# The linear map's sum taken bank by bank, with its half chunks reordered, and most of the last pair's sum moved ahead of the scale's barrier

## The chip, the cores and the metric

One core of a Trainium2 chip runs the kernel. The metric is the device time of one execution in microseconds (us): 477.74 us is the median of three runs before the change (476.50, 477.74 and 479.29).

## The reference

The input x is 32 batches of 64 rows by 1024 columns. Cut to what the change touches:

```python
y = einsum('bct,bcd->bdt', x, weights[condition])        # one 64 x 64 matrix per batch
x = x + autocorrelation_attention(y)
output = einsum('bsi,oi->bso', x, W) + b                 # linear map, 1024 x 1024, float32
sign   = 2 * mask - 1                                    # mask: 32 x 1024 x 1024, int32
diff   = einsum('bsi,bio->bso', x, sign)                 # one 1024 x 1024 matrix of signs per batch
h2     = output + diff * coeff[:, None, None]
x_scale = abs(h2).max() / 127                            # one number over all batches
q   = clip(round(h2 / x_scale), -127, 127)               # int8
out = (q @ w_int.T).bfloat16 * (x_scale * w_scale).bfloat16 + bias
return x + out
```

The mask is 134 MB and is read once. The scale `x_scale` needs h2 of all batches, so the last product (`q @ w_int.T`) can only begin when the last batch's h2 is known: this is the barrier of the title.

## The kernel before, in words

It is written in raw Bass: each engine has its own program, and every order is written out by hand with semaphores.

**Pairs and steps.** Two batches (128 rows) make a pair; there are 16 pairs, 0 to 15 (`LAST`). The main loop runs over pairs `p` and 16 steps `s`. At step `s` of pair `p`, PE multiplies chunk `t = 16p + s` of signs (128 x 1024, in `ring`) in `difference` (L375): steps 0 to 7 are the pair's first batch, 8 to 15 its second, into the two-bank tiles `dif0` and `dif1`.

**The mask.** SP's queue loads two chunks at a time, 1 MB, into a ring of 12 chunks (`load_mask`, L235). A load waits until PE has used the chunks whose place it takes (`sign_used`). ACT (L538) or DVE (L782) turns each chunk from int32 into signs two steps ahead in their programs; DVE does six of sixteen. ACT's queue loads x and stores x1 to a scratch buffer, 512 KB each per pair.

**The linear map.** `linear(p, h)` (L392 to L394) does the map in 16 halves per pair, three matmuls each, into the tile `lin` of two banks: half `h` is input chunk `k = h // 2` into bank `i = h % 2`. Halves 0 to 10 of a pair run at its steps 5 to 15, halves 11 to 15 at steps 0 to 3 of the next pair. When all 16 are done (`lin_mm`), DVE adds both banks at once to the pair's h2 (`add_linear`, L796, semaphore `h2_sb`). Half 0 of the next pair writes the same banks, so it waits for that add.

**The difference's part.** ACT scales one half of `dif` into h2t (`scaled_other_part`, L544), DVE adds the other (`both_parts`, L789).

**Pair 14 and 15.** Pair 14's map ends within its own steps. Pair 15's runs at its steps 4 to 14. At step 0 of pair 15, ACT and DVE first finish pair 14's sum (L544, L789, L796), and only then convert chunks.

**After the last chunk.** PE runs 12 matmuls on nothing that is needed (`keep_warm`, L307); ACT and DVE make the last batch's part and add `lin` (L622, L871, L874); PE transposes the whole pair (L468); DVE adds the bias, takes the maxima (L801, L878) and their maximum (L883). POOL reduces it over partitions, DVE makes the scale (L886 to L903), ACT and DVE round and convert the first pair (L632, L913, L916), while PE runs 32 more of the matmuls that nothing needs. Then PE does the last product, pair by pair (L480, L488).

Of the kernel before, what the change touches and what calls it, by code (L numbers as in the profile page):

```python
# [6 lines left out]
F32 = mybir.dt.float32  # L7
# [9 lines left out]
P = 128  # L17
# [25 lines left out]

DVE_STEPS = (1, 3, 4, 12, 13, 15)
# [26 lines left out]
def act_signs(t):  # L71
    return sum(not by_dve(u) for u in range(t + 1))

# [5 lines left out]
def adaln_attn_ffn(nc, x_in, itok, coeff, mask, cond_w, w2t, b2, wqt, w_scale, bias, t_fwd, t_inv, t_eye, out):  # L79
# [5 lines left out]
    with ExitStack() as ctx:  # L85
# [55 lines left out]
        amax_cols = sb("amax_cols", [P, PAIRS + 1], F32)  # L141
# [7 lines left out]
        fwd_in = over("h2t", "fwd_in", [P, 2 * QT], F32, 15 * 4 * L)  # L149
# [10 lines left out]
        scaled = over("ring", "scaled", [P, 2, L], BF16, 2 * 4 * L)  # L160
        back = over("w_hi", "back", [P, PAIRS, L], F32)
# [23 lines left out]
        def x1_of(pair):  # L185
# [17 lines left out]
        sign_used, lin_first, lin_mm = map(sem, ["sign_used", "lin_first", "lin_mm"])  # L203
        mm_done, last_mm = sem("mm_done"), sem("last_mm")
# [4 lines left out]
        last_part_sb, wq_act, first_rnd, rnd_sb, acc_sb, last_acc = map(  # L209
            sem, ["last_part_sb", "wq_act", "first_rnd", "rnd_sb", "acc_sb", "last_acc"])  # L210
# [9 lines left out]
        last_sum_sb, last_h2_sb, wq_dve, amax_row_sb, sc_sb, scales = map(  # L220
            sem, ["last_sum_sb", "last_h2_sb", "wq_dve", "amax_row_sb", "sc_sb", "scales"])
# [4 lines left out]
        pool_const, table_sb, amax_all_sb = map(sem, ["pool_const", "table_sb", "amax_all_sb"])  # L226
# [4 lines left out]
        def _(sp):  # L231
# [56 lines left out]
            sp.wait_ge(lin_mm, PAIRS)  # L288
# [15 lines left out]
        def _(pe):  # L304
# [49 lines left out]
            def transpose_h2(o, half, bank):  # L354
                pe.wait_ge(h2_sb, o + 1)
# [23 lines left out]
            def linear(p, h):  # L379
                k, i = h // 2, h % 2  # L380
                if h == 0:
                    wait(pe, h2_sb, p)
# [12 lines left out]
                if h == 7:  # L395
                    mm.then_inc(lin_first, 1)
                if h == 15:
                    mm.then_inc(lin_mm, 1)

            def halves_at(p, s):  # L400
                if p == LAST:
                    return {4: [0], 5: [1, 2], 6: [3], 7: [4, 5], 8: [6], 9: [7, 8], 10: [9], 11: [10, 11], 12: [12],
                            13: [13, 14], 14: [15]}.get(s, [])
                if p == LAST - 1:
                    return {5: [0, 1], 6: [2], 7: [3, 4], 8: [5], 9: [6, 7], 10: [8], 11: [9, 10], 12: [11],
                            13: [12, 13], 14: [14], 15: [15]}.get(s, [])
                return [s - 5] if s >= 5 else []

            def linear_at(p, s):
                if s < 4 and 0 < p < LAST:  # L410
                    for h in ([11], [12], [13], [14, 15])[s]:
                        linear(p - 1, h)
                for h in halves_at(p, s):
                    linear(p, h)
# [48 lines left out]
            pe.wait_ge(ht_sb, 2 * LAST)  # L463
            for half in range(2):
                pe.wait_ge(last_h2_sb, half + 1)
                for c in range(4):
                    k = 4 * half + c
                    mm = pe.transpose(quarters(half)[:, c, :], h2t[:, LAST, k, :], eye[:])  # L468
                mm.then_inc(ht_mm, 1)
            keep_warm(32, dif[0][:, 0, :], table)  # L470

            pe.wait_ge(wq_dve, 5)
            pe.wait_ge(wq_act, 3)
# [22 lines left out]
        def _(act):  # L496
# [88 lines left out]
            for p in range(PAIRS):  # L585
                o, n, m = p - 1, p + 1, p + 2
                for s in range(STEPS):
                    if s == 0 and o >= 0:
                        scaled_other_part(2 * p - 1)
                    if s == 1:  # L590
# [3 lines left out]
                    if s == 4:  # L594
# [15 lines left out]
                    convert(STEPS * p + s + LEAD)  # L610
                    if s == 9:
# [3 lines left out]
                    if p == LAST and s in (11, 12, 13):  # L615
                        act.wait_ge(sign_used, CHUNKS - STEPS + 8)
                        integer_weights({11: 5, 12: 6, 13: 7}[s])

            act.wait_ge(sign_used, CHUNKS)
            act.wait_ge(ht_mm, 2 * LAST)  # L620
            for i in range(2):
                nc.scalar.activation(h2_of(LAST)[C:P, i * HALF:(i + 1) * HALF], dif[1][0:C, i, :], ACT.Copy,  # L622
                                     scale=coef[0:C, B - 1:B]).then_inc(last_part_sb, 1)
# [29 lines left out]
        def _(dve):  # L653
# [150 lines left out]
            def abs_max(o):  # L804
                dve.wait_ge(ht_sb, 2 * o + 2)
                nc.vector.tensor_reduce(amax_cols[:, o:o + 1], h2t[:, o].rearrange("p k r -> p (k r)"), AX.X,
                                        ALU.max, apply_absolute_value=True).then_inc(amax_sb, 1)

# [21 lines left out]
            dve.wait_ge(const_in, 32)  # L830

            for p in range(PAIRS):
                o, n, m = p - 1, p + 1, p + 2
                for s in range(STEPS):
                    if p == 0 and s == 5:
                        add_bias(0)
                    if s == 0 and o >= 0:
                        both_parts(2 * p - 1)
                    if s == (0 if p == LAST else 4) and o >= 0:
                        add_linear(o)  # L840
                    convert(STEPS * p + s + LEAD)
# [159 lines left out]
```

## Time and profile before

| what | value |
|---|---|
| three runs: median, lowest, highest | 477.74, 476.50, 479.29 us |
| the profiled execution: its own time | 476.04 us |
| its span, first to last instruction | 474.2 us |
| busy: PE, DVE, ACT | 453.2, 310.0, 311.9 us |
| mean granted TensorE clock | 0.991 |
| HBM read and written | 156.85 and 15.73 MB |

The span is 1.8 us shorter than the profiled execution's own time. An engine's busy time is an average over stages with different limits: the main loop up to about 403 us, the barrier up to about 414 us, and the last product. "Idle before" in a row is the time in which the engine waited just ahead of the instruction, with what ended the wait.

### The profile page before, as it was taken

Reading aid. Unit: us, or ns where it says so; the run is one execution under the profiler, and the core shown is the slowest. Engines: PE = TensorE matmul, PEld = TensorE weight load, DVE = VectorE, ACT = ScalarE, POOL = GpSimd, SP = SyncE. Lnnn points to the kernel's source line nnn. Section 1 sums busy time; section 2 is a strip of 40 time slices with the busy share of each in tenths; the row PEclk is TensorE's granted clock in tenths of the full one; section 3 lists DMA queues with packets and bytes.
Section 4 is the critical chain, followed back from the end, with each engine's and each line's share of the span. In section 5 each row is a group of like instructions: output and inputs, shape, how many; then the busy total and the mean of one; then the engine's idle time right before and its main releaser. Section 6 shows DMA issues by size and latency. Waiting matters only on the chain.

```text
span 474.2 us, 5886 instructions
## 1 busy us (share of the span) xinstructions
PE 453.2 (96%) x2080; PEld 318.0 (67%) x2088; DVE 310.0 (65%) x449; ACT 311.9 (66%) x384; POOL 2.8 (1%) x12
## 2 busy tenths in 40 slices
PE   6978999999999999999999999999999989999996
PEld 2446686868686868677777777777777868444442
DVE  1477666667575757584848475757575755778885
ACT  1578767676767676767676768585858474355662
POOL 2000000000000000000000000000000000000000
PEclk9979999999999999999999999999999999999999
DMA  8999999999999999999999999999999991983334
GB/s 308 360 413 417 423 415 422 414 423 413 420 415 407 416 414 418 388 420 377 420 395 420 366 417 411 416 396 424 380 424 363 336 364 51 347 362 135 161 148 179
DMA packets 32266, 173.06 MB, mean 365 GB/s; under 512 B 6242, under 2 KB 6370, under 8 KB 15842
## 3 DMA queue, kind: packets, MB, share of 16 engines
q1 hardware_dynamic: 27474, 156.27, 81.6%
q10 hardware_dynamic: 4752, 16.32, 8.9%
q8 instruction: 17, 0.28, 0.2%
q14 instruction: 23, 0.19, 0.1%
HBM read 156.85 MB, written 15.73 MB: 364 GB/s over the span
## 4 chain that ended last, share of the span: by engine, by line
PE 84%; DVE 6%; DMA 4%; SPq 2%; ACT 2%; issue 1%; DVEq 0%
PE dif L375 21%; PE lin L392 13%; PE lin L393 12%; PE lin L394 12%; PE dif L488 5%; PE ab L316 5%; DMA w_raw<-in_w2t 4%; DVE h2t L796 4%; PE ab L358 3%; PE ab L351 3%; PE lin L488 3%; PE ab L488 3%; PE dif L307 1%; ACT ring L538 1%; PE dif L480 1%
## 5 line engine op out<-in xcount | busy, mean ns | idle before, releaser
L538 ACT ACTIVATE ring<-ring_i 128x1024 fp32r<-128x1024 int32 x160 | 162.9, 1052 | 39.2 <-DMA ring_i<-in_mask 38.0
L375 PE MATMUL dif<-ring,xs 128*128 128x512 f32 x512 | 174.5, 423 | 5.5 <-ACT ring L538 2.4
L375 PEld LDWEIGHTS dif<-ring,xs 128*128 128x128 f32 x512 | 90.3, 191 | 31.6 <-ACT ring L538 8.5
L392 PE MATMUL lin<-w_hi,xw 128*128 128x512 f32 x256 | 102.1, 399 | 2.5 <-DVE h2t L796 2.5
L393 PE MATMUL lin<-w_lo,xw 128*128 128x512 f32 x256 | 100.6, 393 | 0.0
L394 PE MATMUL lin<-w_hi,xs 128*128 128x512 f32 x256 | 100.0, 391 | 0.0
L782 DVE TENSOR_SCALAR ring<-ring_i 128x1024 fp32r<-128x1024 int32 x96 | 64.3, 684 | 6.4 <-DMA ring_i<-in_mask 6.0
L392 PEld LDWEIGHTS lin<-w_hi,xw 128*128 128x128 f32 x256 | 48.2, 188 | 18.8 <-DVE h2t L796 8.6
L394 PEld LDWEIGHTS lin<-w_hi,xs 128*128 128x128 f32 x256 | 48.2, 188 | 10.9
L393 PEld LDWEIGHTS lin<-w_lo,xw 128*128 128x128 f32 x256 | 48.2, 188 | 10.5
L789 DVE SCALAR_TENSOR_TENSOR h2t<-dif,coef,h2t 64x1024 f32<-64x1024 f32 x31 | 39.7, 1279 | 2.6 <-ACT h2t L544 1.9
L544 ACT ACTIVATE h2t<-dif,coef 64x1024 f32<-64x1024 f32 x31 | 34.5, 1113 | 4.9 <-PE dif L375 4.2
L796 DVE TENSOR_TENSOR h2t<-lin,h2t 128x1024 f32<-128x1024 f32 x15 | 18.4, 1225 | 27.1 <-PE lin L394 27.0
L532 ACT ACTIVATE xw<-xs 128x512 fp32r<-128x512 f32 x32 | 19.9, 622 | 21.2 <-PE lin L394 21.2
L669 DVE TENSOR_REDUCE other<-ab 128x1 f32<-128x256 f32 x16 | 6.8, 424 | 35.0 <-PE ab L337 35.0
L316 PE MATMUL ab<-x,cond 128*128 128x512 f32 x56 | 26.4, 593 | 3.1 <-DMA cond<-in_cond_w 3.1
L801 DVE TENSOR_TENSOR h2t<-ab,bias 128x512 f32<-128x512 f32 x32 | 22.0, 686 | 8.9 <-PE ab L358 5.7
L500 ACT ACTIVATE y<-ab 128x1024 f32<-128x1024 f32 x14 | 14.4, 1028 | 19.0 <-PE ab L316 19.0
L662 DVE TENSOR_TENSOR odd<-y 128x512 f32<-128x512 f32 x15 | 10.4, 694 | 24.6 <-ACT y L500 24.6
L759 DVE TENSOR_TENSOR x<-x,y 128x1024 f32<-128x1024 f32 x15 | 18.4, 1226 | 12.2 <-DVE flag L753 11.0
L521 ACT ACTIVATE xs<-ab 128x512 fp32r<-128x512 f32 x32 | 17.4, 597 | 11.9 <-PE ab L351 11.9
L632 ACT ACTIVATE rnd<-h2t,magic,inv_scale 128x1024 f32<-128x1024 f32 (+1 forms) x17 | 19.9, 1181 | 7.1 <-DVE inv_scale L899 7.1
(105 smaller groups left out, 435.5 us busy)
## 6 DMA issues: line engine op xcount, KB each, us to landing
ring_i<-in_mask SPq DMA_DIRECT2D x128, 1024.0 KB, 12.2
x<-in_x ACTq DMA_DIRECT2D x15, 512.0 KB, 7.9
back<-x_scratch SPq DMA_DIRECT2D x14, 512.0 KB, 10.9
out<-back SPq DMA_DIRECT2D x14, 512.0 KB, 2.6
x_scratch<-x ACTq DMA_DIRECT2D x13, 512.0 KB, 7.6
w_raw<-in_w2t SPq DMA_DIRECT2D x8, 512.0 KB, 15.3
w_words<-in_wqt SPq DMA_DIRECT2D x2, 512.0 KB, 7.8
cond<-in_cond_w SPq DMA_DIRECT2D x32, 16.0 KB, 10.8
```

Source lines behind the costliest of these rows:

```text
L316: mm = pe.matmul(dst[:, i, :], cond[m % 2][:], x_of(m)[:, i * HALF:(i + 1) * HALF], start=True, stop=True)
L375: mm = pe.matmul(dif[par][:, i, :], lhs, ring[:, t % R, i * HALF:(i + 1) * HALF], start=(c == 0), stop=(c == KC - 1))
L392: pe.matmul(lin[:, i, :], xw[:, k, :], w_hi[:, k, cols], start=(k == 0), stop=False)
L393: pe.matmul(lin[:, i, :], xw[:, k, :], w_lo[:, k, cols], start=False, stop=False)
L394: mm = pe.matmul(lin[:, i, :], lo, w_hi[:, k, cols], start=False, stop=(k == KC - 1))
L488: mm = pe.matmul(dst[:, i, :], q8[:, b, k, :], w_bf(k)[:, i * HALF:(i + 1) * HALF], start=(k == 0), stop=(k == KC - 1))
L538: nc.scalar.activation(ring[:, t % R, :], ring_i[:, t % R, :], ACT.Copy, scale=2.0, bias=-1.0)\
L544: nc.scalar.activation(h2_of(b // 2)[r, :].rearrange("p (n c) -> p n c", n=2), dif[b % 2][other_rows], ACT.Copy, scale=coef[other_rows, b: ...
L782: nc.vector.tensor_scalar(ring[:, t % R, :], ring_i[:, t % R, :], 2.0, -1.0, ALU.mult, ALU.add)\
L789: nc.vector.scalar_tensor_tensor(out=part, in0=dif[b % 2][r], scalar=coef[r, b:b + 1], in1=part, op0=ALU.mult, op1=ALU.add).then_inc(s_sb, 1)
L796: nc.vector.tensor_tensor(rows, lin[:], rows, ALU.add).then_inc(h2_sb, 1)
L801: nc.vector.tensor_tensor(h2t[:, o, ks, :], quarters(bank), bias2[:, ks].unsqueeze(2).broadcast_to([P, 4, P]), ALU.add).then_inc(ht_sb, 1)
```

## The change

1. In `linear`, half `h` takes its chunk and bank from a table: the first bank is complete after half 12 instead of half 14. DVE adds the two banks apart (`add_linear(o, 0)` at step 2 and `add_linear(o, 1)` at step 4), and the next pair's map waits for each bank's add where it first writes that bank.
2. In pair 15 the map runs at steps 1 to 11, bank by bank, its first bank in `ab`. At its start ACT and DVE convert before they finish pair 14's sum. DVE adds the map to pair 15's h2 at steps 11 and 12 (with POOL's zeros in the rows of the last batch), and PE transposes it at step 13.
3. After the last chunk, ACT and DVE copy the last batch's `dif` out, one bank each; eight matmuls by `both_rows` (the identity's two halves added, times the last coefficient) transpose, add and scale it at once; DVE adds that to 64 columns of h2t and takes the maxima of those.
4. Of the eight conversions of the int8 weights, DVE does three instead of five and ACT five instead of three, two of them after the last chunk. The matmuls on nothing are 2 and 20 instead of 12 and 32.

```diff
+HALVES = ((0, 0), (1, 0), (0, 1), (1, 1), (2, 0), (2, 1), (3, 0), (3, 1),
+          (4, 0), (4, 1), (5, 0), (6, 0), (7, 0), (5, 1), (6, 1), (7, 1))
+LOW_DONE = HALVES.index((7, 0))
...
+LAST_HALVES = {1: (0,), 2: (1,), 3: (2, 3), 4: (4,), 5: (5, 6), 6: (7,), 7: (8, 9), 8: (10,), 9: (11, 12), 10: (13,),
+               11: (14, 15)}
...
             def linear(p, h):
-                k, i = h // 2, h % 2
-                if h == 0:
-                    wait(pe, h2_sb, p)
+                k, i = HALVES[h]
+                if k == 0:
+                    wait(pe, h2_sb, 2 * p - 1 + i)
...
+            def last_linear(h):
+                i, k = h // KC, h % KC
...
+                dst = (ab[:, 0, :], lin[:, 1, :])[i]
...
+                    if s == 13 and p == LAST:
+                        pe.wait_ge(before_last_sb, 2)
+                        pe.wait_ge(ht_sb, 2 * LAST)
+                        for half in range(2):
+                            for c in range(4):
+                                mm = pe.transpose(quarters(half)[:, c, :], h2t[:, LAST, 4 * half + c, :], eye[:])
+                            mm.then_inc(ht_mm, 1)
...
-            keep_warm(12, dif[0][:, 0, :], table)
...
-            keep_warm(32, dif[0][:, 0, :], table)
...
+            keep_warm(2, dif[0][:, 0, :], table)
+            pe.wait_ge(rows_sb, 2)
+            for half, there in enumerate([last_dif0_sb, last_dif1_sb]):
+                pe.wait_ge(there, 1)
+                for k in range(4 * half, 4 * half + 4):
+                    mm = pe.matmul(lin[:, half, (k % 4) * C:(k % 4 + 1) * C], last_dif[:, k * P:(k + 1) * P],
+                                   both_rows[:], start=True, stop=True)
+                mm.then_inc(last_t, 1)
+            keep_warm(20, dif[0][:, 0, :], table)
...
-            def add_linear(o):
+            def add_linear(o, i):
                 dve.wait_ge(s_sb, 2 * o + 2)
-                dve.wait_ge(lin_mm, o + 1)
-                rows = h2_of(o).rearrange("p (n c) -> p n c", n=2)
-                nc.vector.tensor_tensor(rows, lin[:], rows, ALU.add).then_inc(h2_sb, 1)
+                dve.wait_ge((lin_low, lin_mm)[i], o + 1)
+                cols = slice(i * HALF, (i + 1) * HALF)
+                nc.vector.tensor_tensor(h2_of(o)[:, cols], lin[:, i, :], h2_of(o)[:, cols], ALU.add).then_inc(h2_sb, 1)
...
-            sp.wait_ge(lin_mm, PAIRS)
+            sp.wait_ge(last_lin, 2)
             sp.wait_ge(x1_stored[0], 16 * (X1_KEPT // 2))
```

In the last lines SP's loads of the stored x1 start when pair 15's map is done, three steps earlier than before.

DVE's program at the start of a middle pair (`ring` are the conversions, `h2t<-lin,h2t` the add of the linear map). Before:

```order
L789 SCALAR_TENSOR_TENSOR h2t<-dif,coef,h2t 64x1024
L782 TENSOR_SCALAR ring<-ring_i 128x1024 x2
L796 TENSOR_TENSOR h2t<-lin,h2t 128x1024
L782 TENSOR_SCALAR ring<-ring_i 128x1024
L669 TENSOR_REDUCE other<-ab 128x1
```

and now:

```order
L833 SCALAR_TENSOR_TENSOR h2t<-dif,coef,h2t 64x1024
L826 TENSOR_SCALAR ring<-ring_i 128x1024
L840 TENSOR_TENSOR h2t<-lin,h2t 128x512
L826 TENSOR_SCALAR ring<-ring_i 128x1024 x2
L840 TENSOR_TENSOR h2t<-lin,h2t 128x512
```

The add is two; the first stands one conversion earlier, the second one conversion later than the whole add did.

DVE's program from the last conversions of pair 14 to the first weights in pair 15 (`w_bf` are the int8 weights made bf16). Before:

```order
L777 TENSOR_TENSOR x<-x,bias_row 128x1024
L782 TENSOR_SCALAR ring<-ring_i 128x1024
L789 SCALAR_TENSOR_TENSOR h2t<-dif,coef,h2t 64x1024
L796 TENSOR_TENSOR h2t<-lin,h2t 128x1024
L782 TENSOR_SCALAR ring<-ring_i 128x1024 x3
L816 CAST w_bf_a<-w_words_69 128x1024 x2
```

and now:

```order
L821 TENSOR_TENSOR x<-x,bias_row 128x1024
L826 TENSOR_SCALAR ring<-ring_i 128x1024 x2
L833 SCALAR_TENSOR_TENSOR h2t<-dif,coef,h2t 64x1024
L840 TENSOR_TENSOR h2t<-lin,h2t 128x512 x2
L826 TENSOR_SCALAR ring<-ring_i 128x1024 x2
L873 CAST w_bf_a<-w_words_69 128x1024 x2
```

One of the three conversions now stands ahead of the sum of pair 14.

PE's program from pair 15's last chunks to the last product (`eye,h2t` is the transpose, `inv` the matmuls on nothing). Before, from the last chunk:

```order
L375 MATMUL dif<-ring,xs 128x512 x2
L307 MATMUL dif<-inv 128x512 x12
L468 MATMUL ab<-eye,h2t 128x128 x8
L307 MATMUL dif<-inv 128x512 x32
L480 MATMUL dif<-w_bf_a,q_74 128x512 x8
```

and now, from two chunks before the last:

```order
L399 MATMUL dif<-ring,xs 128x512 x4
L497 MATMUL ab<-eye,h2t 128x128 x8
L399 MATMUL dif<-ring,xs 128x512 x4
L331 MATMUL dif<-inv 128x512 x2
L507 MATMUL lin<-both_rows,last_dif 128x64 x8
L331 MATMUL dif<-inv 128x512 x20
L520 MATMUL dif<-w_bf_a,q_74 128x512 x8
```

The eight transposes went ahead of the last two chunks, and eight matmuls of 64 columns stand where they were.

## Rows read from the trace of the kernel before

**Rows 1.** The page: its first line and the granted clock in 40 slices of the span.

```profile
span 474.2 us, 5886 instructions
...
PEclk9979999999999999999999999999999999999999
```

**Rows 2.** Windows: busy time by engine, granted clock, DMA share, GB/s; start-up and one pair.

```profile
25.50:32.30 6.80, 5.73 (x17) 3.85 (x18) 6.13 (x7) 4.62 (x7) 0.00 (x0) 0.50 1.02 416
...
221.29:244.76 23.47, 23.29 (x111) 17.66 (x109) 15.38 (x23) 16.70 (x22) 0.00 (x0) 1.00 1.01 411
```

**Rows 3.** Timeline of PE in pair 8: start, duration, line, operation, tiles, idle before.

```profile
219.08 0.71 PE L375 MATMUL dif<-ring,xs 128*128 128x512 f32 x2
...
219.63 0.40 PE L392 MATMUL lin<-w_hi,xw 128*128 128x512 f32 x1
...
219.86 0.39 PE L393 MATMUL lin<-w_lo,xw 128*128 128x512 f32 x1
...
221.67 0.71 PE L375 MATMUL dif<-ring,xs 128*128 128x512 f32 x2
...
222.56 0.50 PE L392 MATMUL lin<-w_hi,xw 128*128 128x512 f32 x1 [0.18 <-DVE h2t L796]
...
222.90 0.40 PE L393 MATMUL lin<-w_lo,xw 128*128 128x512 f32 x1
```

**Rows 4.** Waits: who waited for whom, total us, times, longest us.

```profile
PEld lin L392 <- DVE h2t L796: 8.6, 14, 0.6
```

**Rows 5.** Timeline of ACT: conversions that waited for the mask, four of 34.

```profile
47.73 1.06 ACT L538 ACTIVATE ring<-ring_i 128x1024 fp32r<-128x1024 int32 x1 [2.05 <-DMA ring_i<-in_mask]
...
235.90 1.06 ACT L538 ACTIVATE ring<-ring_i 128x1024 fp32r<-128x1024 int32 x1 [2.51 <-DMA ring_i<-in_mask]
...
247.12 2.01 ACT L538 ACTIVATE ring<-ring_i 128x1024 fp32r<-128x1024 int32 x2 [0.43 <-DMA ring_i<-in_mask]
...
258.44 1.06 ACT L538 ACTIVATE ring<-ring_i 128x1024 fp32r<-128x1024 int32 x1 [1.58 <-DMA ring_i<-in_mask]
```

**Rows 6.** Timeline of PE's weight loads: chunk 152, the first that 247.12 converts.

```profile
249.57 0.41 PEld L375 LDWEIGHTS dif<-ring,xs 128*128 128x128 f32 x2
```

**Rows 7.** Mask loads (L235) from issue to landing, in 57 to 80, 221 to 245, 362 to 386 us.

```profile
DMA to landing us min/median/max: 10.9/12.2/13.1
...
DMA to landing us min/median/max: 11.4/12.6/13.5
...
DMA to landing us min/median/max: 6.7/7.3/9.1
```

**Rows 8.** Timeline of the first chunks of pair 15: PE's weight loads and DVE.

```profile
381.12 0.87 PEld L375 LDWEIGHTS dif<-ring,xs 128*128 128x128 f32 x4
...
382.00 1.29 DVE L789 SCALAR_TENSOR_TENSOR h2t<-dif,coef,h2t 64x1024 f32<-64x1024 f32 x1 [1.89 <-ACT h2t L544]
...
385.21 0.77 PEld L375 LDWEIGHTS dif<-ring,xs 128*128 128x128 f32 x4 [1.81 <-DVE ring L782]
```

**Rows 9.** Timeline after the last chunk, all engines.

```profile
403.28 1.25 ACT L622 ACTIVATE h2t<-dif,coef 64x512 f32<-64x512 f32 x2 [6.31 <-PE dif L375]
...
407.61 7.07 PE L307 MATMUL dif<-inv 128*128 128x512 bf16 x31
...
409.74 0.17 DVE L883 TENSOR_REDUCE amax<-amax_cols 128x1 f32<-128x17 f32 x1
...
413.00 0.43 DVE L916 TENSOR_SCALAR q<-rnd 128x512 bf16<-128x512 f32 x1
...
414.30 1.61 PEld L480 LDWEIGHTS dif<-w_bf_a,q 128*128 128x128 bf16 x8
```

**Rows 10.** Groups of instructions: operation, shape, count, busy us, mean ns, idle before.

```profile
L316 PE MATMUL ab<-x,cond 128*128 128x512 f32 x56 | 26.4, 593 | 3.1 <-DMA cond<-in_cond_w 3.1
...
L669 DVE TENSOR_REDUCE other<-ab 128x1 f32<-128x256 f32 x16 | 6.8, 424 | 35.0 <-PE ab L337 35.0
...
L553 ACT ACTIVATE w_bf_b<-w_words 128x1024 bf16<-128x1024 int8 x3 | 2.9, 1040 | 0.0
...
L351 PEld LDWEIGHTS ab<-eye,x_pair 128*128 128x128 f32 x8 | 1.1, 206 | 0.1
```

More of the change, by code:

```diff
@@ L72, in act_signs, with linear_halves @@
     return sum(not by_dve(u) for u in range(t + 1))
+def linear_halves(p, s):
+    if p == LAST - 1 and s >= 5:
+        return [(p, h) for h in ((0, 1), (2,), (3, 4), (5,), (6, 7), (8,), (9, 10), (11,), (12, 13), (14,), (15,))[s - 5]]
+    if s >= 5:
+        return [(p, s - 5)]
+    if s < 4 and p > 0:
+        return [(p - 1, h) for h in ((11,), (12,), (13,), (14, 15))[s]]
+    return []
+LAST_HALVES = {1: (0,), 2: (1,), 3: (2, 3), 4: (4,), 5: (5, 6), 6: (7,), 7: (8, 9), 8: (10,), 9: (11, 12), 10: (13,),
+               11: (14, 15)}
 def rows_of(b):
@@ L160, in adaln_attn_ffn @@
         scaled = over("ring", "scaled", [P, 2, L], BF16, 2 * 4 * L)
+        last_dif = over("ring", "last_dif", [P, L], F32, (W1_SLOT + 1) * 4 * L)
         back = over("w_hi", "back", [P, PAIRS, L], F32)
@@ L396, in linear, with linear_at @@
                     mm.then_inc(lin_first, 1)
+                if h == LOW_DONE:
+                    mm.then_inc(lin_low, 1)
                 if h == 15:
                     mm.then_inc(lin_mm, 1)
-            def halves_at(p, s):
-                if p == LAST:
[L402 to L414, printed above, removed]
+            def last_linear(h):
+                i, k = h // KC, h % KC
+                if h == 0 or h == KC // 2:
+                    pe.wait_ge(xw_sb, 2 * LAST + h // 4 + 1)
+                if h == KC:
+                    pe.wait_ge(h2_sb, 2 * LAST)
+                dst = (ab[:, 0, :], lin[:, 1, :])[i]
+                lo = xs[LAST % 2][:, k, 1:3, :].rearrange("p a r -> p (a r)")
+                cols = slice(i * HALF, (i + 1) * HALF)
+                pe.matmul(dst, xw[:, k, :], w_hi[:, k, cols], start=(k == 0), stop=False)
+                pe.matmul(dst, xw[:, k, :], w_lo[:, k, cols], start=False, stop=False)
+                mm = pe.matmul(dst, lo, w_hi[:, k, cols], start=False, stop=(k == KC - 1))
+                if k == KC - 1:
+                    mm.then_inc(last_lin, 1)
+            def linear_at(p, s):
+                if p == LAST:
+                    for h in LAST_HALVES.get(s, ()):
+                        last_linear(h)
+                else:
+                    for pair, h in linear_halves(p, s):
+                        linear(pair, h)
             pe.wait_ge(warm_sb, 1)
@@ L610, in _ @@
                     convert(STEPS * p + s + LEAD)
+                    if s == 0 and p == LAST:
+                        side_by_side(p, 0)
+                        scaled_other_part(2 * p - 1)
+                    if s == 2 and p == LAST:
+                        side_by_side(p, 1)
                     if s == 9:
@@ L614, in _ @@
                         weights_high({2: 3, 3: 4, 4: 5, 6: 6, 8: 7}[s])
-                    if p == LAST and s in (11, 12, 13):
+                    if p == LAST and s in (12, 13, 14):
                         act.wait_ge(sign_used, CHUNKS - STEPS + 8)
-                        integer_weights({11: 5, 12: 6, 13: 7}[s])
+                        integer_weights(s - 9)
             act.wait_ge(sign_used, CHUNKS)
[L620 to L623, printed above, removed]
+            nc.scalar.activation(last_dif[:, 0:HALF], dif[1][:, 0, :], ACT.Copy).then_inc(last_dif0_sb, 1)
+            integer_weights(6)
+            integer_weights(7)
             act.wait_ge(scales, 1)
@@ L861, in _ @@
                         folds(m)
[L862 to L874 removed]
+                    if p == LAST and s in (5, 6, 8):
+                        integer_weights({5: 0, 6: 1, 8: 2}[s])
@@ L882, in _ @@
-            dve.wait_ge(amax_sb, PAIRS + 1)
+            dve.wait_ge(ht_sb, 2 * LAST + 2)
+            abs_max_of(h2t[:, LAST, :, 0:C], LAST)
+            dve.wait_ge(sign_used, CHUNKS)
+            nc.vector.tensor_copy(last_dif[:, HALF:L], dif[1][:, 1, :]).then_inc(last_dif1_sb, 1)
+            for half in range(2):
+                ks = slice(4 * half, 4 * half + 4)
+                dve.wait_ge(last_t, half + 1)
+                nc.vector.tensor_tensor(h2t[:, LAST, ks, C:P],
+                                        lin[:, half, 0:4 * C].rearrange("p (k r) -> p k r", k=4),
+                                        h2t[:, LAST, ks, C:P], ALU.add)\
+                    .then_inc(ht_sb, 1)
@@ L883, in _ @@
+            for half in range(2):
+                dve.wait_ge(ht_sb, 2 * LAST + half + 3)
+                abs_max_of(h2t[:, LAST, 4 * half:4 * half + 4, C:P], PAIRS + half)
+            dve.wait_ge(amax_sb, PAIRS + 2)
             nc.vector.tensor_reduce(amax[:], amax_cols[:], AX.X, ALU.max).then_inc(amax_row_sb, 1)
```

84 lines of the change are left out of this document (43 added, 41 removed).

## The prediction

> **What bounds the kernel now.** I read the page first. Its clock slices stand at 9 nearly throughout [rows 1], so from there on a duration from one place holds in another; the exception is the start-up, where a window of 6.80 us has a granted clock of 0.50, the 1.2 GHz level [rows 2]. The windows came next: in a pair of the middle, 23.47 us long, PE is busy for 23.29, POOL not at all, DVE for 15.38 and ACT for 16.70; but the DMA share is 1.01 in the same window [rows 2]. So two things can each set the period of a pair, PE and the mask's transfers, and the question for every microsecond that PE is given is whether the mask comes as much earlier.
>
> The waits name the stall that the split add goes for: PE's weight loads for `lin` waited for DVE's add of the linear map, 8.6 us in all [rows 4]. The timelines of ACT and PE then tell how near the mask is to being late [rows 5 to 7]. Last, the two places with waits outside the steady pairs: the first chunks of pair 15 [rows 8] and the barrier [rows 9].
>
> **Steady pairs.** PE's timeline has the same step with and without the stall. Without it, the chunk at 219.08 is followed by its linear map at 219.63, 0.55 later, and that by the next matmul 0.23 later. At the stall it is 221.67 to 222.56, 0.89, and then 0.34 [rows 3]. The difference is 0.34 + 0.11 = 0.45 us a pair. The add of each bank now stands at least a step ahead of the half that needs it, so the stall goes whole; over the 14 waits [rows 4] that is 6.4 us (0.455 each before rounding), if nothing else is late. DVE's two adds cost more together than the one did, by some 0.15 us, and it has 8 us idle in a pair [rows 2]. DVE now waits twice for PE; behind the second wait stand conversions of chunks that PE reaches two to three steps of 1.5 us later, so 0.7 us of adding is covered.
>
> Something else is late next: the mask. Of ACT's 34 conversions that waited for it I take the one at the same place in two pairs, eight pairs apart. It began at 47.73 and at 235.90: 188.17 / 8 = 23.52 us a pair, no shorter than PE's 23.47, and its wait grew from 2.05 to 2.51 [rows 5]. A load took 12.2 us from issue to landing at the beginning, 12.6 in the middle; at the end, where no x is loaded any more, 7.3 [rows 7]. Were the queue merely kept waiting by PE, the landing times would not have stayed this long. I read this as transfers that are at their own limit through most of the loop. After 250 they catch up: the conversion at 258.44 is only 22.54 after the one at 235.90 [rows 5]. What PE can win before that is the slack of the tightest chunk. The conversions at 247.12 began on landing; the first of them, chunk 152, was there at about 247.12 + 1.06 + 0.06 = 248.24 and PE loaded it at 249.57 [rows 5, 6]: 1.3 to 1.4 us. Afterwards two pairs or so at 0.46 add 0.9 to 1.0. I take 1.4 + 1.0 = **2.4 us**, between 0 (the mask gives nothing) and 6.4 (it gives all).
>
> A rule speaks for the upper end. The Trainium skill, "DMA: Bandwidth & Descriptors", section "Where 436 GB/s comes from", puts the ceiling of the ports at 435.2 GB/s, and that of HBM transfers of one core at about 358. The second does not hold here: the window shows 411. By the first, the pair's 411 GB/s x 23.47 us = 9.65 MB would pass in an estimated 22.2 us, and the saving on PE would be nearly whole; no run here shows 435, and the landing times above do not look like a queue with 1.3 us to spare.
>
> **Start of pair 15.** The first four chunks start at 381.12 (two are in that row) and the last at 385.21, 4.09 us for three chunks which by themselves are 0.45 to 0.47 apart (the row of four loads: 0.87 for two chunks). About 2.7 of the 4.09 is waiting, because the sum of pair 14 (1.29 + 1.23 us on DVE) stands ahead of the conversion [rows 8]. Now a conversion goes first, and pair 15's map begins at step 1, so PE has work while DVE sums. Against that stand the eight transposes that are now ahead of the last two chunks: 1.1 us [rows 10]. They were after the last chunk before, where the next term counts their absence. 2.7 - 1.1 = 1.6; I take **1.5 us**, between 1.0 (a remainder of the wait stays) and 1.6. The loads of x1 on SP's queue start three steps earlier, when the mask is all loaded: nothing.
>
> **The barrier.** Before, from the last `dif` (403.28, ACT's start) to the first load of the last product (414.30) is 11.02 us; the maximum's row is at 409.74, 6.46 after; the first half of q was there at 413.43, 3.69 after that, and PE was 0.87 later still since its 31 recorded matmuls on nothing ran from 407.61 for 7.07 us [rows 9]. Now: a copy of a bank, 0.67 (ACT's two pieces of 512 took 1.25 together [rows 9]); DVE copies the other beside it, and is at most 0.6 later because it has just taken pair 15's other maxima. Eight matmuls of 64 columns in float32: the trace has none. The nearest below are transposes with weights of the same size, 1.1 for eight; the farthest above the 56 records of float32 by 512 columns at 593 ns, two records a matmul: 26.4 / 28 = 0.94 of busy time each, 7.5 for eight [rows 10]. With an eighth of those columns the transposes are much nearer; I double them for the two passes: 2.2. Then the last half's add and maximum, 256 columns each, 0.42 as the reduction of that shape [rows 10]: 0.84. Five hand-overs between engines at 0.12: 0.6. The maximum's row starts at 0.67 + 2.2 + 0.84 + 0.6 = 4.3, and 3.69 later q is there: 8.0. Twenty matmuls on nothing at 7.07 / 31 = 0.23 take 4.6 from about 3.1 on, so they are done at 7.7 and keep nobody waiting; with 0.2 for the hand-over PE starts 8.2 after the last `dif`. 11.02 - 8.2 = **2.8 us**; with the transposes' price undoubled 3.9, with 7.5 it is -2.5. ACT's two late conversions of weights, 1.04 each [rows 10], end at 0.67 + 2.1 = 2.8, long before the scale at about 7. DVE's two small instructions at the start cost at most 0.3 and lie beside waits for loads; POOL's zeros lie in its idle time [rows 2].
>
> **Sum.** 2.4 + 1.5 + 2.8 = 6.7. The profiled execution took 476.04, so 469.3; the median stands 1.70 above it, hence **471.0**. What a measurement of this kernel can tell from no change is about 0.5%, 2.4 us: faster is below 475.35, slower above 480.1.
>
> **The rivals.**
> Mask limits, as forecast: 471.0, chance 0.52.
> *PE's saving comes whole.* 6.4 + 1.5 + 2.8 = 10.7: 467.0. For it: PE's busy share of 23.29 in 23.47, and the catching up after 250. Against it: the landings that are 23.52 apart and their 12 us. 0.20.
> *Little is gained.* The mask, already slipping 0.05 a pair, gives 0.4, and the small float32 matmuls cost in the middle of their bounds, 4.9 instead of 2.2, so that the barrier gains 0.1: 0.4 + 1.5 + 0.1 = 2.0, so 475.7. For it: no row has these matmuls; against: their 64 columns. 0.21. This one lies on the border of no change.
> *Slower: the transfers suffer.* PE asks for loads earlier, more of them are under way together, and landings come farther apart instead of equally. It decides from +0.44 us a pair: 13 pairs x 0.44 = 5.7, less the slack of 1.4, eats the 4.3 of the other two terms. At +0.7 it is 9.1 - 1.4 - 4.3 = 3.4 slower, 481.1. For it: the wait that already grew by 0.46 in eight pairs; against: a load is issued only when its place in the ring is free, so no more are under way than before. 0.07.
> That the split does not remove the stall is possible only if DVE reaches the first add late; it has 8 us in a pair to spare, and the case would give the 4.3 of the rest, inside the range.
> Fewer matmuls on nothing might let the clock fall in the barrier to the level seen in the start-up [rows 2], with 0.8 us of PE idle between; half the clock over a stretch as long as that, 6.8 us, costs 3.4. I give it no case of its own, and let the range take it.
>
> **How the numbers follow.** Range 466.0 to 476.0: below, the full saving with the lower price of the small matmuls; above, the border of the third case. Faster: the first two cases and four tenths of the third, 0.52 + 0.20 + 0.08 = 0.80; no change the rest of the third, 0.13; slower 0.07.
>
> **What would show it.** In the waits, the row of `lin` for DVE's add is gone. Right: pairs stay near 23.4 for the first half of the loop and PE now waits for conversions, ACT for the mask, landings still 12 us or more; after 250 pairs shrink to 23.0. If pairs are 23.0 from the start, the second case is right and my reading of the landings wrong. Pair 15 starts without the wait of 1.81; the maximum's row comes 4 to 5 us after the last `dif`, the last product 8 after it, at clock 1.00. If the eight small matmuls take over 4 us, or the clock after the barrier is 0.5, the third term is wrong.

## The result and the profile after

| what | before | changed |
|---|---|---|
| median of 6 runs each | 477.37 us | 470.84 us |
| lowest and highest | 476.50, 479.29 us | 470.25, 471.80 us |
| profiled execution: its own time | 476.04 us | 470.83 us |
| its span | 474.2 us | 469.0 us |

The ratio is 0.9862 with a 95% interval of 0.9840 to 0.9883: 6.5 us faster, against 6.7 forecast, and 470.84 against 471.0. The kernel is faster by more than 0.5%.

A sum that comes out right can hide terms that do not. So the two profiled executions are cut at the same four places: the start of pair 1, the start of pair 15, the last chunk's end and the start of the last product. First the changed kernel's page, its median issue-to-landing time of the mask in us being the last column of the third line:

```profile
span 469.0 us, 5906 instructions
...
PEclk9979999999999999999999999999999999999999
...
ring_i<-in_mask SPq DMA_DIRECT2D x128, 1024.0 KB, 13.5
```

and the same line of the kernel before:

```profile
ring_i<-in_mask SPq DMA_DIRECT2D x128, 1024.0 KB, 12.2
```

The clock is at its upper level as before [rows 1]. Mask loads took longer to land, not shorter. The timeline of the changed kernel at the cuts, PE's weight loads, then the tail on all engines (start, duration, line, operation, tiles, idle before):

```profile
51.96 0.41 PEld L399 LDWEIGHTS dif<-ring,xs 128*128 128x128 f32 x2
...
381.09 0.87 PEld L399 LDWEIGHTS dif<-ring,xs 128*128 128x128 f32 x4
...
382.68 0.41 PEld L399 LDWEIGHTS dif<-ring,xs 128*128 128x128 f32 x2
...
399.55 0.86 PEld L497 LDWEIGHTS ab<-eye,h2t 128*128 128x128 f32 x8 [0.30 <-DVE h2t L863]
...
401.61 0.60 ACT L665 ACTIVATE last_dif<-dif 128x512 f32<-128x512 f32 x1 [3.28 <-PE dif L399]
...
402.35 1.97 PE L507 MATMUL lin<-both_rows,last_dif 128*128 128x64 f32 x16 [0.33 <-ACT last_dif L665]
...
405.47 0.17 DVE L951 TENSOR_REDUCE amax<-amax_cols 128x1 f32<-128x18 f32 x1
...
408.74 0.43 DVE L984 TENSOR_SCALAR q<-rnd 128x512 bf16<-128x512 f32 x1
...
409.28 1.42 PEld L520 LDWEIGHTS dif<-w_bf_a,q 128*128 128x128 bf16 x8 [1.14 <-issue]
```

In the kernel before, pair 1 began here:

```profile
50.78 0.41 PEld L375 LDWEIGHTS dif<-ring,xs 128*128 128x128 f32 x2
```

With [rows 8] and [rows 9] for the other cuts of before, the stages are:

| stage | before | changed | difference |
|---|---|---|---|
| start to pair 1 | 50.78 | 51.96 | +1.18 |
| pairs 1 to 14 | 381.12 - 50.78 = 330.34 | 381.09 - 51.96 = 329.13 | -1.21 |
| pair 15, to ACT's first piece of the last `dif` | 403.28 - 381.12 = 22.16 | 401.61 - 381.09 = 20.52 | -1.64 |
| barrier, to the first load of the last product | 414.30 - 403.28 = 11.02 | 409.28 - 401.61 = 7.67 | -3.35 |
| last product and the end | 474.2 - 414.3 = 59.9 | 469.0 - 409.28 = 59.7 | -0.2 |

That sums to the 5.2 us between the spans. So in this pair of executions the steady loop, whose stall is gone whole, brought nothing net: pair 15 starts at the same microsecond. Either the transfers took the gain away, as the prediction said, or one start-up of 1.2 us hid it. The waits of the changed kernel bear on it (who waited for whom: total us, times, longest us):

```profile
ACT ring L578 <- DMA ring_i<-in_mask: 65.7, 44, 3.0
DVE ring L826 <- DMA ring_i<-in_mask: 34.7, 27, 5.5
...
PEld dif L399 <- ACT ring L578: 8.0, 17, 2.2
...
PEld dif L399 <- DVE ring L826: 6.2, 11, 1.4
```

In the kernel before these were

```profile
ACT ring L538 <- DMA ring_i<-in_mask: 38.0, 34, 2.5
...
DVE h2t L796 <- PE lin L394: 27.0, 14, 2.0
...
PEld dif L375 <- ACT ring L538: 8.5, 17, 2.2
...
DVE ring L782 <- DMA ring_i<-in_mask: 6.0, 2, 5.8
...
PEld dif L375 <- DVE ring L782: 4.2, 8, 1.8
```

The row of [rows 4] is gone, and the conversions of ACT and DVE wait 56 us more for the mask than before. Part of that is only the place: DVE used to wait 27.0 us for the map instead. PE's own waits for conversions grew by 1.5 us in the whole kernel (8.0 + 6.2 against 8.5 + 4.2). In the loop the step is clearer: from 100 to 300 us they went from 2.8 + 1.0 to 2.9 + 4.4 us, while 5.5 us of waiting for the add went away. This speaks for the first reading, but it is argued from one execution of each; which of the two holds is a matter for experiments.

### The profile page after: what moved, and what is told of

Same layout as the page of the kernel before. It is cut to its first block, busy times and chain, and to the rows that moved or that the text cites. A ratio compares the mean times of both kernels' runs of the same rounds, so it can differ in the third digit from the quotient of the medians.

```text
span 469.0 us, 5906 instructions
## 1 busy us (share of the span) xinstructions
PE 452.7 (97%) x2075; PEld 317.8 (68%) x2082; DVE 312.6 (67%) x466; ACT 313.1 (67%) x385; POOL 3.8 (1%) x13
## 4 chain that ended last, share of the span: by engine, by line
issue 85%; PE 12%; DMA 1%; DVE 1%; POOL 0%; ACT 0%; ACTq 0%; POOLq 0%; DVEq 0%
PE dif L528 5%; PE lin L528 3%; PE ab L528 3%; DMA inv_in<-in_t_inv 1%; PE dif L520 1%; POOL h2t L1033 0%; ACT rnd L676 0%; DVE x L1017 0%; POOL inv L1030 0%; ACT acc L693 0%; ACTq L606 0%; ACTq L605 0%; DVE rnd L981 0%; DVE q L984 0%; POOLq L107 0%
## 5 line engine op out<-in xcount | busy, mean ns | idle before, releaser
L417 PE MATMUL lin<-w_lo,xw 128*128 128x512 f32 x240 | 94.5, 394 | 0.0
L416 PE MATMUL lin<-w_hi,xw 128*128 128x512 f32 x240 | 94.3, 393 | 0.0
L418 PE MATMUL lin<-w_hi,xs 128*128 128x512 f32 x240 | 93.9, 391 | 0.0
L826 DVE TENSOR_SCALAR ring<-ring_i 128x1024 fp32r<-128x1024 int32 x96 | 65.9, 689 | 35.1 <-DMA ring_i<-in_mask 34.7
L417 PEld LDWEIGHTS lin<-w_lo,xw 128*128 128x128 f32 x240 | 45.2, 188 | 10.3
L418 PEld LDWEIGHTS lin<-w_hi,xs 128*128 128x128 f32 x240 | 45.2, 188 | 10.2
L416 PEld LDWEIGHTS lin<-w_hi,xw 128*128 128x128 f32 x240 | 45.2, 188 | 10.1
L340 PE MATMUL ab<-x,cond 128*128 128x512 f32 x56 | 28.5, 633 | 2.1 <-DMA cond<-in_cond_w 2.1
L803 DVE TENSOR_TENSOR x<-x,y 128x1024 f32<-128x1024 f32 x15 | 18.4, 1225 | 12.2 <-DVE flag L797 11.0
L813 DVE TENSOR_TENSOR xs<-ab,xs 128x512 fp32r<-128x512 f32 x32 | 20.5, 682 | 2.6 <-ACT xs L561 2.6
L840 DVE TENSOR_TENSOR h2t<-lin,h2t 128x512 f32<-128x512 f32 x30 | 20.6, 688 | 0.6 <-PE lin L418 0.2
## 6 DMA issues: line engine op xcount, KB each, us to landing
ring_i<-in_mask SPq DMA_DIRECT2D x128, 1024.0 KB, 13.5
```

The lines of the kernel that those rows point to most:

```text
L340: mm = pe.matmul(dst[:, i, :], cond[m % 2][:], x_of(m)[:, i * HALF:(i + 1) * HALF], start=True, stop=True)
L416: pe.matmul(lin[:, i, :], xw[:, k, :], w_hi[:, k, cols], start=(k == 0), stop=False)
L417: pe.matmul(lin[:, i, :], xw[:, k, :], w_lo[:, k, cols], start=False, stop=False)
L418: mm = pe.matmul(lin[:, i, :], lo, w_hi[:, k, cols], start=False, stop=(k == KC - 1))
L826: nc.vector.tensor_scalar(ring[:, t % R, :], ring_i[:, t % R, :], 2.0, -1.0, ALU.mult, ALU.add)\
L840: nc.vector.tensor_tensor(h2_of(o)[:, cols], lin[:, i, :], h2_of(o)[:, cols], ALU.add).then_inc(h2_sb, 1)
```

## The experiments

**Is it the mask that eats the gain? Four kernels, two by two.** The split alone in the kernel before (split_alone), and both again with the stores of x1 cut to an eighth (few_before and few_split).

```diff
-                k, i = h // 2, h % 2
-                if h == 0:
-                    wait(pe, h2_sb, p)
+                k, i = HALVES[h]
+                if k == 0:
+                    wait(pe, h2_sb, 2 * p - 1 + i)
...
+                    if s == 2 and 0 <= o < LAST - 1:
+                        add_linear(o, 0)
+                    if s == 4 and 0 <= o < LAST - 1:
+                        add_linear(o, 1)
```

> Only the first point of the change, put into the kernel before: the map's halves reordered, the add in two. Theory (transfers set the pace of the loop, in the profile of the change pair 15 starts at 381.1 as before): the stall for DVE's add is gone from the waits, PE waits for conversions instead, pair 15 starts between 380.0 and 381.1, and the time is within 1.5 us of the kernel before's. Rival (PE sets the pace, and the start-up of the profiled execution of the change hid the gain): pair 15 starts near 375 and the time falls by 5 to 6.5 us.

```diff
-                act.dma_start(x1_dram[n], x_of(n)[:]).then_inc(x1_stored[n % 2], 16)
+                act.dma_start(x1_dram[n][0:16], x_of(n)[0:16]).then_inc(x1_stored[n % 2], 16)
...
-                sp.dma_start(back[:, pair, :], x1_dram[pair]).then_inc(x1_back[pair], 16)
+                sp.dma_start(back[:, pair, :], x_rows[pair]).then_inc(x1_back[pair], 16)
```

> The kernel before with an eighth of each store of x1 (16 of 128 rows); the loads back come from the input x, so the output lacks the attention's part in 14 pairs. It takes 14 x 0.46 MB from the loop's transfers, 0.44 MB of about 9.65 MB a pair, so at an unchanged rate 22.4 us of transfers a pair, below PE's 23.47. Theory: the loop is then bound by PE with its stall, pairs of 23.3 to 23.5, 0 to 3 us faster than the kernel before. Rival (the mask was late for another reason than the sum of bytes): unchanged, waits for the mask as before.

> few_before with the halves reordered and the add in two. Theory: with the transfers out of the way the split gives what PE's rows say, 14 x 0.45 = 6.3 us: 5 to 6.5 us below few_before. Rival (the split gives nothing on PE either, or the pace is set by something else): within 1.5 us of few_before.

| | all stores | an eighth of the stores |
|---|---|---|
| kernel before | 478.31 | 477.65 |
| with the split alone | 476.02 | 471.04 |
| difference | 2.3 | 6.6 |

All four were timed side by side; the ratios to the kernel before are 0.9937 (0.9913 to 0.9962) for the split alone, 0.9986 (0.9970 to 1.0002) and 0.9858 (0.9834 to 0.9882). The same edit on PE is worth 2.3 us where the stores share the transfers with the mask, and 6.6 where they hardly do. The forecast's upper bound, 6.4, was what PE could give; the 2.4 it took is near the 2.3 that the mask allowed. Whether the stores count by their bytes or by being writes, these four do not separate. The waits with few stores, first without and then with the split:

```profile
PEld lin L392 <- DVE h2t L796: 8.6, 14, 0.6
...
ACT ring L538 <- DMA ring_i<-in_mask: 0.3, 1, 0.3
```

```profile
DVE h2t L803 <- PE lin L399: 8.5, 14, 0.6
...
ACT ring L545 <- DMA ring_i<-in_mask: 0.8, 1, 0.8
```

The stall for the add is there in the first and gone in the second. In neither does ACT wait 1 us for the mask; DVE waits for it once, 5.8 and 5.6 us, a wait of that length being in every profile here. Windows of 200 us of the loop show PE's side of it, again without and with the split (columns: window, its length, busy PE, PEld, DVE, ACT, POOL, granted clock, DMA share, GB/s):

```profile
100.00:300.00 200.00, 198.37 (x931) 149.95 (x931) 129.52 (x188) 140.06 (x181) 0.00 (x0) 1.00 0.98 382
```

```profile
100.00:300.00 200.00, 200.00 (x954) 154.41 (x953) 134.51 (x200) 142.47 (x187) 0.00 (x0) 1.00 0.99 394
```

With the split PE's records leave no idle time; from the start of pair 1 to that of pair 14 its pairs are (351.32 - 51.87) / 13 = 23.03 us, where the stall made them (357.65 - 52.16) / 13 = 23.50:

```profile
51.87 0.19 PEld L380 LDWEIGHTS dif<-ring,xs 128*128 128x128 f32 x1
...
351.32 0.41 PEld L380 LDWEIGHTS dif<-ring,xs 128*128 128x128 f32 x2
```

```profile
52.16 0.19 PEld L375 LDWEIGHTS dif<-ring,xs 128*128 128x128 f32 x1
...
357.65 0.41 PEld L375 LDWEIGHTS dif<-ring,xs 128*128 128x128 f32 x2
```

0.47 us a pair, where the prediction read 0.45 from one place. The expectation for the split alone was too low (within 1.5 us), because it trusted the one profile of the change.

**The split taken out again (old_sum).** PE's side of the edit; DVE adds both banks at once again.

```diff
-                k, i = HALVES[h]
-                if k == 0:
-                    wait(pe, h2_sb, 2 * p - 1 + i)
+                k, i = h // 2, h % 2
+                if h == 0:
+                    wait(pe, h2_sb, p)
```

> The changed kernel with the first point undone in pairs 0 to 14: old order of halves, one add. Theory: 470.8 to 472.0, the same as the changed kernel within 1 us, because the 0.45 us a pair that PE loses again is time in which it waited for the mask. Rival: 476 to 477.5.

472.21 us, ratio 0.9875 (0.9853 to 0.9896): 0.6 to 1.4 us more than the changed kernel, by ratio or by medians, with intervals that overlap, and 2.1 us more by ratio than a second series of the changed kernel below (0.9832). That is near the 2.3 which the split alone brought, and more than the expectation's 1 us; it is far from the rival's 476. Pairs 1 to 14 took 330.38 in its profile, as before.

**PE given 3.6 us a pair (less_pe).** If transfers set the pace, taking work from PE must do next to nothing.

```diff
-                pe.matmul(lin[:, i, :], xw[:, k, :], w_lo[:, k, cols], start=False, stop=False)
```

> The changed kernel without the second of the three matmuls of each half of the map in pairs 0 to 14 (x times the weights' low part), so PE has 16 x 0.23 = 3.6 us less to do in each of these pairs. Theory (transfers set the pace): PE waits for conversions instead, pairs stay at 23.0 to 23.4 us, pair 15 starts at 376 to 381 and the time is 466 to 470.5. Rival (PE sets the pace): pairs of 19.8, pair 15 starts near 328, the time is near 418.

465.65 us, 5.2 less than the changed kernel, where PE was spared 34.7 us of busy time (452.7 to 418.0). Its loop, and then the starts of pair 2 and pair 14 in the changed kernel:

```profile
50.78 0.19 PEld L399 LDWEIGHTS dif<-ring,xs 128*128 128x128 f32 x1
...
72.30 0.42 PEld L399 LDWEIGHTS dif<-ring,xs 128*128 128x128 f32 x2
...
284.01 0.42 PEld L399 LDWEIGHTS dif<-ring,xs 128*128 128x128 f32 x2
...
353.51 0.42 PEld L399 LDWEIGHTS dif<-ring,xs 128*128 128x128 f32 x2
...
374.45 0.66 PEld L399 LDWEIGHTS dif<-ring,xs 128*128 128x128 f32 x3
```

```profile
50.00:353.00 303.00, 273.75 (x1211) 185.83 (x1210) 203.92 (x299) 215.13 (x273) 0.00 (x0) 1.00 1.01 412
```

```profile
74.98 0.41 PEld L399 LDWEIGHTS dif<-ring,xs 128*128 128x128 f32 x2
...
356.27 0.41 PEld L399 LDWEIGHTS dif<-ring,xs 128*128 128x128 f32 x2
```

Pairs 1 to 13 took (353.51 - 50.78) / 13 = 23.29 us with PE idle for a tenth of the time. The rival's 19.8 did not come. Pairs 2 to 13 took 353.51 - 72.30 = 281.21 us, in the changed kernel 356.27 - 74.98 = 281.29: there PE's lighter work brought nothing. Only pair 1 fell to 21.52, and pair 14, in which no x is loaded any more, to 20.94; with a start of pair 1 that was 1.2 earlier, this carried the time 0.35 below what was expected. Pairs 2 to 10 took (284.01 - 72.30) / 9 = 23.52 us each: that is the period of the transfers, the 23.52 at which the prediction found the landings. 412 GB/s is then the rate of the loop when the transfers set its pace; windows of a few us in the tail show up to 417. At 412 the 9.65 MB of a pair take 23.4 us, more than PE's 23.03. The Trainium skill, "DMA: Bandwidth & Descriptors", section "Where 436 GB/s comes from", gives 435.2 GB/s for the ports and about 358 for HBM transfers; the trace lies above the second and 5% below the first. At 435.2 those 9.65 MB would take an estimated 22.2 us, less than PE's 23.03; no run here shows that rate.

**The same cut of the stores in the changed kernel (few_after), and the changed kernel again.** The edit is that of few_before.

> The changed kernel with an eighth of each store of x1, the loads back from x (the output lacks the attention's part in 14 pairs). Theory (transfers hold back some 4 of the 6.4 us that PE could give): pairs of 23.03, pair 15 starts near 376, the time is 465.5 to 467.5, that is 4 to 5 us below the changed kernel, where few_before lay only 0.7 below the kernel before. Rival: within 1.5 us of the changed kernel.

> The changed kernel once more, beside the kernels below. Time 470 to 472. If the 1.2 us by which pair 1 started later in the profiled execution of the change came from the start-up's clock, which differs from execution to execution, pair 15 starts between 379 and 380.5 in this profile where the start-up ran at the higher clock, and the pairs from 1 to 15 take 327 to 329 us in either case.

465.34 (ratio 0.9741, 0.9716 to 0.9767) against 469.81 (0.9832, 0.9806 to 0.9857), timed side by side: the transfers hold 4.5 us back. In few_after pairs 1 to 13 are 23.02 each and pair 15 starts at 376.43. The second profile of the changed kernel has pair 1 at 51.71, pair 15 at 381.12, that is 329.41 for pairs 1 to 14, a little over what was expected, and its start-up was again late. But the late start is not the change's: pair 1 began at 50.78, 51.87, 52.16 and 52.39 in the four profiles with the old start-up (before, few_split, few_before, split_alone), 51.8 on average, and at 51.96 and 51.71 in the two of the changed kernel. The profile of the kernel before was an early one. Over the profiles with all stores and without the split pairs 1 to 14 took 330.34 and 330.38; with it 329.13, 329.41, 327.89 (split_alone), 328.38, 326.80 and 327.88 (sum_first, more_warm and no_warm below), 328.2 on average: the split is worth 2.1 us, from 0.9 to 3.6 in a single execution. The two kernels at the end, whose first loads differ, took 329.24 and 328.40.

**Pair 14's sum ahead of the conversions again (sum_first).** DVE's side of the edit; ACT's scaled half moves likewise.

```diff
-                    if s == 0 and 0 <= o < LAST - 1:
+                    if s == 0 and o >= 0:
                         both_parts(2 * p - 1)
+                    if s == 0 and p == LAST:
+                        add_linear(o, 0)
+                        add_linear(o, 1)
                     convert(STEPS * p + s + LEAD)
```

> The changed kernel with pair 14's sum put ahead of the first conversions of pair 15 again (ACT's scaled half and DVE's three instructions), all else as changed. Theory: the first four chunks of pair 15 take about 4 us again, of which the map, which now has a half at each of steps 1 to 3, covers 0.7 to 1.4; 1.0 to 2.5 us slower than the changed kernel (471.8 to 473.3). Rival (the order did nothing; the 1.6 us of pair 15 came from taking the map one step less tightly): within 0.5 us of the changed kernel.

472.01 us, ratio 0.9879 (0.9852 to 0.9905), 1.2 more by medians, which the times alone leave unclear. The profile shows the place:

```profile
379.94 0.87 PEld L399 LDWEIGHTS dif<-ring,xs 128*128 128x128 f32 x4
...
382.44 0.19 PEld L435 LDWEIGHTS ab<-w_hi,xw 128*128 128x128 f32 x1 [1.64 <-ACT xw L572]
...
383.01 0.42 PEld L399 LDWEIGHTS dif<-ring,xs 128*128 128x128 f32 x2
...
401.98 0.60 ACT L664 ACTIVATE last_dif<-dif 128x512 f32<-128x512 f32 x1 [4.59 <-PE dif L399]
```

The third chunk comes 3.07 us after the first, in the changed kernel 1.59 (382.68 - 381.09), and the pair takes 22.04 instead of 20.52. The order is worth 1.5 us, which is nearly all that pair 15 gained. PE's wait here is not for a conversion of the mask but 1.64 us for `xw`, x made ready for the map, which ACT now makes only after its half of the sum: the early map too depends on the order.

**The matmuls on nothing: as many as before (more_warm), and none (no_warm).**

```diff
-            keep_warm(2, dif[0][:, 0, :], table)
+            keep_warm(12, dif[0][:, 0, :], table)
...
-            keep_warm(20, dif[0][:, 0, :], table)
+            keep_warm(32, dif[0][:, 0, :], table)
```

> The changed kernel with 12 and 32 matmuls on nothing, as before, in place of 2 and 20. Theory (each is on the path once its cover is gone): ten more of 0.23 us ahead of the small matmuls, less the 0.8 us that PE waits there, is 1.5 us; twelve more behind them are 2.8 us against 0.7 to 1.1 us of waiting, so 1.7 to 2.1 more: 3 to 3.8 us slower than the changed kernel, 474 to 475. Rival (the barrier's length is set by the maximum and the scale, not by PE): within 1 us of the changed kernel.

For none, both lines are taken out.

> The changed kernel without the 22 matmuls on nothing after the last chunk. Theory: PE is not waited for in either place, so the barrier itself is the same length; but PE idles some 5 us ahead of the last product, and if its clock falls for it, as it did after the waits of the start-up, some microseconds of the product run at 1.2 GHz: 1 to 4 us slower. Rival (the clock does not fall for a wait of this length): 470.5 to 471, no difference.

With 12 and 32: 473.58 us, ratio 0.9916 (0.9890 to 0.9943), 2.7 slower than the changed kernel by medians, a little under the 3 to 3.8 expected. The barrier in its profile, from the last `dif` to the product:

```profile
399.44 0.60 ACT L665 ACTIVATE last_dif<-dif 128x512 f32<-128x512 f32 x1 [2.51 <-PE dif L399]
...
403.58 7.07 PE L331 MATMUL dif<-inv 128*128 128x512 bf16 x32
404.89 0.17 DVE L951 TENSOR_REDUCE amax<-amax_cols 128x1 f32<-128x18 f32 x1
...
408.16 0.43 DVE L984 TENSOR_SCALAR q<-rnd 128x512 bf16<-128x512 f32 x1
...
410.27 1.61 PEld L520 LDWEIGHTS dif<-w_bf_a,q 128*128 128x128 bf16 x8
```

410.27 - 399.44 = 10.83 us, 3.16 more than 7.67: the barrier is nearly as long as before the change, although q is ready at 408.59, because PE is not ready until 410.27. So all but 0.2 of the 3.35 need the smaller counts.

With none: 472.89 us, ratio 0.9889 (0.9861 to 0.9918), 2.1 slower by medians, though its barrier (407.75 - 400.08 = 7.67) is the changed kernel's to the hundredth. The price stands behind the barrier:

```profile
400.08 0.60 ACT L663 ACTIVATE last_dif<-dif 128x512 f32<-128x512 f32 x1 [2.86 <-PE dif L399]
...
407.75 0.14 PEld L518 LDWEIGHTS dif<-w_bf_a,q 128*128 128x128 bf16 x2 [5.09 <-issue]
407.77 3.57 PE L518 MATMUL dif<-w_bf_a,q 128*128 128x512 bf16 x8 [4.98 <-DVE q L982]
```

```profile
407.70:413.70 6.00, 5.92 (x15) 2.21 (x16) 2.08 (x4) 2.00 (x2) 0.00 (x0) 0.53 1.03 416
```

and in the changed kernel, for the same work,

```profile
409.20:412.50 3.30, 3.14 (x14) 1.49 (x16) 2.12 (x4) 2.04 (x2) 0.00 (x0) 1.00 1.02 417
```

After 4.98 us without a matmul PE ran the first pair's product at about half its clock (0.53, the 1.2 GHz level), 6.0 us instead of 3.3. That is 2.7 us, of which the times show 2.1. With twenty such matmuls the clock was 1.00 and nobody was delayed; with thirty-two it was 1.00 too, and the product was delayed.

**A version meant to beat both.** The transfers are the limit, and in the first 5 us their share is 0.65. The second mask load and the first weight load move from SP's queue, where they stand behind the loads of the tokens, to ACT's; the second kernel moves the third mask load too.

```diff
-            load_mask(1)
-            load_w(0)
             load_mask(2)
...
             load_x(1)
+            act.dma_start(ring_i[:, 2:4, :], mask_units[1]).then_inc(mask_in[1], 16)
+            act.dma_start(w_raw[:, 0, :], w2t[:, 0, :]).then_inc(w_in[0], 16)
             act.wait_ge(y_mm, 1)
```

> A version meant to beat both: the changed kernel with the second mask load and the first weight load issued on ACT's queue at about 3 us instead of SP's at 7 to 8 us, behind the loads of the tokens. If every microsecond of idle transfers counts (DMA share 0.65 in the first 5 us), up to 1.5 us faster, 469 to 470.5. Rival: what PE waits for in the start-up (x and the condition's matrix) lands later by as much, no difference or up to 1 us slower.

> early_loads with the third mask load on ACT's queue too. By the same theory up to 2 us faster than the changed kernel; by the rival 0 to 2 us slower, since a megabyte more is ahead of what PE waits for.

468.66 us (five runs from 468.41 to 468.95), ratio 0.9817 (0.9795 to 0.9839), and 469.70 with the third load, 0.9829 (0.9804 to 0.9854), beside 469.81 for the changed kernel timed with them. The first is 1.15 below it by medians, but the intervals overlap, so that it beats the changed kernel is likely and not settled; both are clearly faster than the kernel before. The profile shows where it would come from, the changed kernel's second run first, then this version:

```profile
5.00:10.00 5.00, 2.94 (x10) 0.98 (x8) 0.69 (x1) 0.00 (x0) 2.56 (x4) 1.00 0.97 348
```

```profile
5.00:10.00 5.00, 2.94 (x10) 0.90 (x7) 0.69 (x1) 0.64 (x1) 2.67 (x4) 1.00 1.04 408
...
49.98 0.19 PEld L397 LDWEIGHTS dif<-ring,xs 128*128 128x128 f32 x1
```

60 GB/s more from 5 to 10 us, and pair 1 starts at 49.98 instead of 51.71. The first 5 us themselves did not change (share 0.65). But with the third load moved too the same window moved 396 GB/s and pair 1 started at 51.60, no earlier than in the changed kernel. So that earlier loads start the loop earlier is not shown.

## Why the prediction was right

**The steady pairs: 2.4 forecast, 2.1 on average over six profiles with the split, 2.3 by time.** The step that carried it was to ask what is late next when a stall goes. The landings 23.52 us apart and the issue-to-landing times of 12 us [rows 5, 7] said that the mask was at its limit, and the four kernels show it: the full 6.6 us come as soon as the stores of x1 are cut. less_pe then shows the 23.52 itself. A loop that is stalled at 23.47 and one whose transfers need 23.52 run alike, so what is left for the split is to spend what the mask is ahead, at the beginning, and to gain where x is no longer loaded, at the end. Against the two profiles without the split pairs 1 to 10 gave 1.3 us and pairs 11 to 14 gave 0.9, on average over the six, where 1.4 and 1.0 were forecast; in single executions the 1.3 was anything from 0.0 to 2.8. The detail was less good. The 0.45 us a pair was 0.47. The slack is spent at once and not spread over the first half: pairs ran at 23.0 from the start, for one pair in the changed kernel and for seven in more_warm, and then at about 23.5. By the prediction's own sign, 23.0 from the start, the second case would have been right, and it was not. Pairs did not shrink for good after 250: in the changed profile pairs 11 and 12 took 46.1 us together and pair 13 gave half a microsecond back. And one execution scatters by more than the term: the profile of the change alone would have said that the split gives nothing net.

**The start of pair 15: 1.5 forecast, 1.64 measured**, of which the order of sum and conversions is 1.5 (sum_first). The transposes inside the loop cost 0.86 and a wait of 0.30, as the 1.1 that was set against the gain (that row of [rows 10] counts the weight loads of eight other transposes of the same size).

**The barrier: 2.8 forecast, 3.35 measured.** The first copy took 0.60 against 0.67; the eight small matmuls, of which no row was known, 1.97 against 2.2, so taking them near the transposes and far from the 7.5 was right. They are 16 records, two a matmul, as assumed. The maximum's row came 405.47 - 401.61 = 3.86 after the last `dif` instead of 4.3: 0.3 of that is the copy and the small matmuls, and beside the 0.84 of adding and reducing the hand-overs took 0.45 instead of 0.6. The way from there to q was 409.17 - 405.47 = 3.70, as before. The last 0.11 to PE's load is what was 0.87 before; more_warm shows that the longer runs of matmuls would have taken back nearly all of the term. The clock stayed at its upper level, as taken; no_warm, which leaves out all 22, shows that this hung on them.

**What was put at nothing.** DVE's two instructions at the start, ACT's two late conversions of weights (done at 404.1, the scale at about 407) and the earlier loads of x1 show in none of the stages: what the last product took differs by 0.2. The start-up was 1.18 later in this profile, but as late in kernels that have the old one.

**The sum.** The terms by their own measurements are 2.1 + 1.6 + 3.35 = 7.1 us. The times gave 6.5 in the first series and 476.92 - 469.81 = 7.1 in the second. The terms were sound, but that 6.7 came within 0.2 of the first series is in part luck: the steady pairs alone scatter by more.

**The rivals.** The whole saving did not come at full traffic, and it came where its condition was made true: few_after lies at 465.34, where that case forecast 467.0. Little gain and slower transfers did not come: landing times rose from 12.2 to 13.5 us, but the loads kept the pace.

## What to carry to other kernels

When a stall is taken from an engine that is busy 99% of the time, look for a second resource with the same period before adding up the gain. The best sign was not its busy share but the time from issue to landing, compared with a stretch where that traffic is lighter. Matmuls that only keep the clock up can be too few and too many, and they must be counted again when the wait that they fill gets shorter.

## What the runs showed of the hardware that was not expected

The DMA share says little near its end. With an eighth of the stores it was 0.98, and 0.99 with the split, and nothing waited for the mask; at 1.01 the mask set the pace. The landing times tell the cases apart: 7.3 to 7.8 us with few stores, 12.2 to 13.5 with all of them, 14.0 when PE had less to do.

The start of pair 1 scattered from 50.8 to 52.6 us over the profiles with the old order of loads, with the mean granted clock of 5 to 20 us between 0.77 and 1.00; few_after was late (52.32) at a clock of 1.00, so the clock alone does not explain it, and its cause was not tried.
